# Thirteen of 32 residual additions moved from GpSimd instructions to accumulating DMAs

### Which function is being tuned?

```python
h = _gn(x)                                   # (x - mean) / sqrt(var + eps), groups of 4 channels
out = _conv(sign(_pad(h)), sign(w1))         # 2 x 3 taps
out = relu(_bn(out, gamma1, beta1, mean1, var1))
out = _conv(sign(_pad(out)), sign(w2))
out = relu(_bn(out, gamma2, beta2, mean2, var2) + h)
return x + out
```

### Which lines change?

For odd images below 27 GpSimd issues one DMA from `u` to `xs` that adds to its destination, as soon as the ReLU of that image is done. Its completion is counted on one of four new semaphores, and the store of that image and the next use of its `u` slot wait on that one. Even images and the last five are added as before.

```diff
+        x_added = [sem(f"x_added{j}") for j in range(BATCH)]
...
+        def by_dma(i):
+
+            return i % 2 == 1 and i < B - TAIL
+
         def added(i):
 
-            return sum(ADDS // HALVES if n >= B - TAIL else ADDS for n in range(i + 1))
+            return sum(0 if by_dma(n) else ADDS // HALVES if n >= B - TAIL else ADDS for n in range(i + 1))
+
+        def wait_added(eng, i):
+
+            if by_dma(i):
+                eng.wait_ge(x_added[i % BATCH], 16 * (i // BATCH + 1))
+            else:
+                eng.wait_ge(out_ready, added(i))
...
             for i in range(B - TAIL):
-                sp.wait_ge(out_ready, added(i))
+                wait_added(sp, i)
                 sp.dma_start(out_dram[i], xs[:, i, :]).then_inc(stored, 16)
...
                 if i >= BATCH:
 
-                    dve.wait_ge(out_ready, added(i - BATCH))
+                    wait_added(dve, i - BATCH)
...
                 if not 0 <= i < B - 1:
                     return
+                if by_dma(i):
+                    if h0 == 0:
+                        pool.wait_ge(v_ready, i + 1)
+                        pool.dma_start(image(i), u[:, i % BATCH, :], accum_op=ALU.add).then_inc(x_added[i % BATCH], 16)
+                    return
                 if h0 == 0:
                     pool.wait_ge(v_ready, i + 1)
```

### What did one profiled run look like?

How to read it: one execution, slowest core, us unless ns; L and a number is a source line. 1 busy time by engine, 2 the same in 40 slices (tenths; PEclk the granted TensorE clock), 3 DMA queues, 4 the chain that set the end, 5 groups by cost and what they waited for, 6 DMA issues and landing times.

```text
span 166.5 us, 2385 instructions
## 1 busy us (share of the span) xinstructions
PE 142.9 (86%) x625; PEld 59.9 (36%) x625; DVE 149.9 (90%) x288; ACT 134.2 (81%) x150; POOL 136.7 (82%) x232
## 2 busy tenths in 40 slices
PE   7876999798999979996999789996999879999500
PEld 2233444243444324442444334442444334444100
DVE  3599999999999999999999999999996999886891
ACT  3447757899979987999699987998799996979640
POOL 1754525288999999999999999999999999999990
PEclk9999999999999999999999999999999999999975
DMA  5999999999998232024233333215113333324388
GB/s 163 386 404 407 401 402 371 370 384 372 348 385 339 109 147 113 23 118 170 82 126 130 126 126 126 108 72 202 66 66 126 126 126 126 126 90 166 151 302 303
DMA packets 10524, 34.49 MB, mean 207 GB/s; under 512 B 1296, under 2 KB 1296, under 8 KB 10512
## 3 DMA queue, kind: packets, MB, share of 16 engines
q1 hardware_dynamic: 10368, 34.35, 53.2%
q10 hardware_dynamic: 144, 0.00, 0.0%
HBM read 17.57 MB, written 16.78 MB: 206 GB/s over the span
## 4 chain that ended last, share of the span: by engine, by line
POOL 40%; DVE 32%; issue 10%; PE 5%; ACT 5%; DMA 3%; DVEq 1%; SPq 1%; POOLq 0%; ACTq 0%
POOL xs L634 31%; DVE bn L331 10%; DVE diffs L376 8%; DVE u L402 5%; DMA xs<-x 3%; POOL rstd L604 3%; DVE mean_sq L349 3%; PE acc L685 2%; DVE stat L352 2%; PE acc L724 2%; POOL gtmp L596 2%; ACT u L301 1%; POOL gtmp L598 1%; ACT planes L274 1%; DVE xs L425 1%
## 5 line engine op out<-in xcount | busy, mean ns | idle before, releaser
L634 POOL TENSOR_TENSOR xs<-xs,u 128x256 f32<-128x256 f32 x116 | 100.3, 894 | 6.2 <-DVE diffs L376 3.4
L724 PE MATMUL acc<-diffs,w_sign 128*128 128x512 bf16 x324 | 80.0, 383 | 3.8 <-DVE diffs L376 2.7
L376 DVE TENSOR_TENSOR diffs<-planes 128x1088 bf16<-128x1088 bf16 x54 | 44.9, 850 | 5.4 <-ACT planes L274 5.4
L706 PE MATMUL acc<-planes,w_sum 128*128 128x512 bf16 x162 | 44.5, 383 | 5.3 <-DVE u L402 5.3
L724 PEld LDWEIGHTS acc<-diffs,w_sign 128*128 128x128 bf16 x324 | 30.9, 97 | 45.7 <-DVE diffs L376 6.5
L331 DVE BATCH_NORM_STATS2 bn<-xs 128x6 f32<-128x512 f32 x64 | 42.4, 675 | 3.1 <-DMA xs<-x 3.1
L402 DVE SCALAR_TENSOR_TENSOR u<-acc,y_scale,xs 128x512 f32<-128x512 f32 x62 | 42.4, 724 | 0.9 <-POOL xs L634 0.7
L301 ACT ACTIVATE u<-u,z_bias,rstd 128x1024 f32<-128x1024 f32 x31 | 38.4, 1240 | 1.6 <-DVE u L402 1.6
L274 ACT ACTIVATE planes<-acc,th_bias 128x1024 bf16<-128x1024 f32 x32 | 35.6, 1113 | 4.9 <-PE acc L724 3.0
L259 ACT ACTIVATE planes<-xs,neg_mean 128x1024 bf16<-128x1024 f32 x32 | 36.8, 1150 | 3.2 <-POOL neg_mean L562 2.4
L287 ACT COPY acc<-acc 128x512 f32<-128x512 f32 x50 | 29.3, 586 | 11.0 <-PE acc L706 11.0
(11 more groups left out here) (59 smaller groups left out, 44.4 us busy)
## 6 DMA issues: line engine op xcount, KB each, us to landing
xs<-x SPq DMA_DIRECT2D x31, 512.0 KB, 5.5
out<-xs SPq DMA_DIRECT2D x27, 512.0 KB, 2.6
out<-xs SPq DMA_DIRECT2D x10, 256.0 KB, 2.3
w_raw<-w SPq DMA_DIRECT2D x2, 384.0 KB, 6.3
xs<-x SPq DMA_DIRECT2D x2, 256.0 KB, 2.9
prm_sb<-prm ACTq DMA_DIRECT2D x1, 4.0 KB, 3.0
```

Source lines behind the costliest of these rows:

```text
L376: nc.vector.tensor_tensor(diffs[l][:, q].rearrange("p e r c -> p e (r c)"), even, odd, ALU.subtract).then_inc(diffs_ready[l], 1)
L634: nc.gpsimd.tensor_tensor(xi, xi, u[:, i % BATCH, half(h, ADDS)], ALU.add).then_inc(out_ready, 1)
L706: ins = nc.tensor.matmul(sums[:, 0, :], w_sum[:, l, k, :], planes[l][:, i % SLOTS[l], EROWS:EROWS + HR, k:k + W], start=(k == 0), stop=(k ...
L724: ins = nc.tensor.matmul(sums[:, e, :], w_sign[:, l, e * KW + k, :], diffs[l][:, q, e, :, k:k + W], start=False, stop=(k == KW - 1), skip_ ...
```

### What were the times without the change?

| what | us |
|---|---|
| median of three runs (168.32 to 168.46) | 168.39 |
| the profiled execution: its own time | 168.36 |
| its span in the trace | 166.5 |
| VectorE busy (90% of the span) | 149.9 |
| TensorE busy (86%) | 142.9 |
| GpSimd busy (82%) | 136.7 |
| ScalarE busy (81%) | 134.2 |

### What did the forecast say?

The prediction took VectorE, slowed by GpSimd beside it, as the bound, with TensorE's floor next. 0.9 us per period over five and a half periods, about 5 us, took 168.4 to 163.4 us, range 160 to 171.

### Did it help?

Faster: a run takes 5.4% less time than it did.

The changed kernel takes 159.2 us (159.12 to 159.94, four runs) against 168.43 us: a ratio of 0.9463, 95% interval 0.9434 to 0.9491.

A forecast was written before the change was run, and what follows sets the result against it.

The forecast's parts named there:

- What bounds the kernel: Middle of the kernel: VectorE never rests, busy 19.5 of each 20 us, slowed by GpSimd working beside it.
- the fold's two operations: VectorE's two operations on four columns, 681 and 650 ns: shortening them may give 1.0 us per four images.
- What VectorE gets back: VectorE in the middle, per four images: 1.1 us and 1.0 us from two groups of operations, 2.1 us together.
- seven differences: VectorE's differences, 867 ns on average though some take 0.70 us: seven per period at 0.16 us less give 1.1 us.
- 0.9 us per period: Gain taken for each four-image period in the middle; 5.0 us over five and a half periods.
- the right floor: TensorE in the middle: 75 matmuls per period at 0.22 us make 16.5 us, so at most 1.7 of 18.2 us saved.
- The end: At the kernel's end, VectorE's wait of 0.7 us for GpSimd's last additions may shrink.
- the fold is free: In the middle: the folds fall into steps whose image now goes by DMA; their two small operations may give 1.0 us.
- The DMA's slack: u is written again about 13 us after relu, while plain 512 KB transfers land in 2.6 to 5.5 us.
- The danger that the prediction named: First 50 us: accumulating DMA issues or lands slowly, VectorE stalls before u, about 172 us; chance of slower 0.25.

### Why the gain was almost twice what was predicted

**The cause.** In the kernel before, GpSimd's additions of `u` to `xs` and VectorE's operations with two inputs in SBUF held each other up, and GpSimd was so full that its additions could no longer stay in the gaps that the program leaves them. Half of the additions gone gives GpSimd 5 us of room per 16.6 us; the others then wait for their gap, and VectorE needs 1.66 us less per four images (17.74 to 16.08 us), while its operations with one input in SBUF kept their length (675 and 679 ns for the moments, 718 and 724 ns for `u`). That puts it below TensorE, which now sets 16.63 us per four images in place of 18.22 us. The proof of the holding up: three extra additions (2.33 us per four images) put back on GpSimd in the changed kernel, on a tile of their own, beside the differences, made it 172.0 to 172.5 us; three clearings of the same length, which read nothing, left it at 158.8 to 160.7 us against 159.2 us.

The Trainium skill, SBUF — State Buffer, section "Who interferes with whom", says that a VectorE instruction with two inputs in SBUF contends with a GpSimd instruction that reads SBUF and not with one that only writes there. These two runs agree: 4.06 us for a pair of differences beside the extra additions, 1.79 us beside the clearings.

**What bounds the kernel: right, but half of it.** The prediction named VectorE as the engine without rest and GpSimd's work beside it as what stretches it: the differences to 867 ns, the fold's two operations (the product and sum on four columns with which VectorE starts the group sums of four images) to 681 and 650 ns. That was measured: they fell to 781, 152 and 162 ns. What it passed over is that GpSimd was full as well. Busy 17.15 us of 18.22 with 27 instructions and their gaps, it had no wait to speak of. With the even images' additions replaced by clearings of 0.90 us, which spare the fold, the kernel still took 165.5 us, because GpSimd then needed up to 18.55 us for four images. Part of that fullness is the holding up itself: an addition took 877 ns before and 744 ns after the change, 2.1 us over the sixteen of a period. How much a full GpSimd would cost if nothing held it up, no run shows.

**What VectorE gets back: 2.1 us forecast, 1.6 us measured.** The fold gave 1.02 us as forecast; seven differences gave 0.60 us and not 1.1 us, as those beside the remaining additions stay long (up to 1,160 ns).

**The steps that failed: 0.9 us per period, and nothing counted for the end.** The forecast's 5.0 us were 0.9 us in each of five and a half periods and nothing behind them; of the 9.2 us measured, 7.0 us had been won when TensorE ended and 2.25 us came after. The prediction had the right floor, 75 matmuls at 0.22 us or 16.5 us per four images (measured 16.63 us), and then took only half of the distance, because three engines would run close to their floors and half of the additions remain. Nothing was lost to that: TensorE was busy 20.00 of 20 us, and a period saved 1.59 us. Over five and a half periods that would be 8.7 us; the first period (17.65 us, with two waits for the DMA) and the last stretch, from the products of image 24 on, where TensorE had been busy 38.33 of 39.92 us before, took part of it back.

**The end: 0.7 us named, none counted, 2.25 us measured.** From TensorE's last product to the end it was 10.35 us before and 8.10 us after. Before, GpSimd's lag had piled up: 20 additions of a quarter image each were left from 144.85 us on, and VectorE's last additions ran beside them. The lag is a matter of GpSimd's fullness: with clearings of 0.90 us in place of the odd or of the even images' additions this end still took 10.4 and 10.1 us, and with the odd additions simply left out 8.1 us.

**Why the fold is free: a wrong reason.** The prediction said that the folds lie in steps whose image now goes by DMA. With the even images by DMA instead, the fold's operations were as short (155 and 162 ns) and the time the same, 159.5 us. The odd images' additions wait behind the fold anyway; it was the even image ahead of it that ran late into it. In the kernel before, clearings in place of the even images' additions freed the fold (157 and 162 ns), and clearings in place of the odd images' left it at 683 and 649 ns.

**The DMA's slack: shorter than forecast at first.** The forecast gave the transfer 13 us from the ReLU to the next write of `u`. For image 1 it was 12.3 us (34.58 to 46.92 us), but GpSimd came to the issue only at 37.46 us, behind its additions of image 0; the DMA, beside loads and stores that filled the DMA engines (a share of 1.03 from 40 to 60 us), then took longer than the 9.5 us left:

```profile
37.46 1.12 POOL L642 DMA_DIRECT2D xs<-u  x1
...
47.70 1.41 DVE L414 SCALAR_TENSOR_TENSOR u<-acc,y_scale,xs 128x512 f32<-128x512 f32 x2 [0.78 <-DMA xs<-u]
```

VectorE waited once more, 0.52 us at 57 us, and never after: the DMA landed in 5.4 us (median; 10.1 us at most). The danger that the prediction named, a microsecond for each of five early images, adds up to 173.4 us and not to its 172; what came of it was 1.3 us in two waits. Without any DMA, the odd additions simply left out, the kernel takes 158.1 us, so the accumulating DMA costs 1.1 us.

### What carries over to other kernels?

An instruction on four columns that takes 0.68 us, where the same one takes 0.15 us elsewhere, is a sign of being held up, and who holds it is seen in the timeline beside it; a replacement that is as long but reads nothing tells holding up from mere occupation in one run. Look at a second engine's gaps, not only at its share: GpSimd at 94%, with 1.07 us of idle time spread over 27 instructions, was full, and being late moved its work into the places that the program had kept it out of. When relief takes an engine below the next floor, take the floor itself as the likely case, and let the doubt about it widen the range.

### What did the runs show of the hardware that was not expected?

- Being held up can last for a whole burst: beside three GpSimd additions that ran back to back for 2.33 us, the longest difference took 2.99 us, where the median is 0.72 us.
- An accumulating DMA from SBUF to SBUF takes about twice the engines' time of a plain transfer: 13 of 512 KB took 22.6% of 16 engines over 157.3 us, 2.7 us each, while the 34.35 MB of plain loads and stores took 56.2%, 1.35 us for each 512 KB (524 KB in thousands of bytes). How much of this is the adding and how much the path from SBUF to SBUF, no run separates.

```profile
q1 hardware_dynamic: 10368, 34.35, 56.2%
q0 software_dynamic: 1872, 6.82, 22.6%
```

- GpSimd pays 0.92 us for each issue, against 2.79 us for four unhindered additions, and its small operations right behind an issue take longer: 646 to 655 ns on average (56 to 128 us) for three operations on four columns that took 198 ns with the odd additions left out and no DMA. No run here tells why.
